# The place of the weight-quantisation adds in the order of the sweep's instructions

**Trace summary.** How to read it: one execution, slowest core, us unless ns; L and a number is a source line. 1 busy time by engine, 2 the same in 40 slices (tenths; PEclk the granted TensorE clock), 3 DMA queues, 4 the chain that set the end, 5 groups by cost and what they waited for, 6 DMA issues and landing times.

```text
span 2336.3 us, 17907 instructions; the slowest of 8 cores (2316.6 to 2336.3 us)
## 1 busy us (share of the span) xinstructions
PE 1438.2 (62%) x5961; PEld 571.6 (24%) x5961; DVE 701.9 (30%) x1363; ACT 681.6 (29%) x641; POOL 10.1 (0%) x19
## 2 busy tenths in 40 slices
PE   0154677676774534242457615788888888628999
PEld 0011222222222211011112202333333333203444
DVE  0011322322223333333332322454545455300111
ACT  0000032233223353535420011556565555400000
POOL 0000000000000000000000000000000000000000
PEclk9987876766566756565666757899999999858999
DMA  8631044334434536455410096212121212185554
GB/s 118 95 60 35 13 158 171 135 121 171 155 108 141 181 135 220 150 201 188 163 63 27 27 183 136 71 52 82 41 82 41 81 41 68 37 161 135 144 146 133
DMA packets 309130, 261.32 MB, mean 112 GB/s; under 512 B 262640, under 2 KB 262768, under 8 KB 305776
## 3 DMA queue, kind: packets, MB, share of 16 engines
q10 hardware_dynamic: 144384, 132.13, 19.6%
q1 hardware_dynamic: 160160, 117.55, 16.3%
q0 software_dynamic: 4496, 10.50, 3.4%
HBM read 159.50 MB, written 69.21 MB: 98 GB/s over the span
## 4 chain that ended last, share of the span: by engine, by line
PE 42%; DMA 19%; DVE 10%; ACTq 9%; ACT 9%; issue 5%; SPq 3%; DVEq 2%; POOLq 0%
ACTq L68 9%; PE pbA L541 8%; PE pbA L1005 7%; PE pbV L1014 6%; PE pbV L1160 5%; PE pbA L1160 5%; DMA pchunk<-wg 3%; DMA pchunk<-wu 3%; PE pbV L541 3%; DMA pchunk<-wd 3%; PE pbA L250 3%; DMA wfqT<-s_wfq 3%; DMA wdT<-s_dq 3%; ACT tq L1056 2%; ACT hqb L1060 2%
## 5 line engine op out<-in xcount | busy, mean ns | idle before, releaser
L1005 PE MATMUL pbA<-wgT,aq2T 128*128 128x512 bf16 x1024 | 271.0, 411 | 125.4 <-ACT silu_b L1020 57.1
L1014 PE MATMUL pbV<-wuT,aq2T 128*128 128x512 bf16 x1024 | 251.5, 388 | 36.8 <-DMA wuT<-s_uq 36.8
L541 PE MATMUL pbA<-wckT,xrT 128*128 128x512 bf16 x512 | 208.6, 581 | 30.6 <-DVE xrT L609 30.6
L1028 DVE SCALAR_TENSOR_TENSOR hmid<-pbV,smal,silu_b 128x512 f32<-128x512 f32 x128 | 96.1, 751 | 318.3 <-ACT silu_b L1020 203.6
L603 PE MATMUL pbtr<-identb,xr_buf 128*128 128x128 bf16 x256 | 32.4, 307 | 237.6 <-DVE xr_buf L597 237.6
L1005 PEld LDWEIGHTS pbA<-wgT,aq2T 128*128 128x128 bf16 x1024 | 102.8, 103 | 267.8 <-issue 168.6
L1160 PE MATMUL pbA<-wdT,hqT 128*128 128x512 bf16 x512 | 125.1, 396 | 70.2 <-DMA wdT<-s_dq 70.2
L1014 PEld LDWEIGHTS pbV<-wuT,aq2T 128*128 128x128 bf16 x1024 | 102.8, 100 | 170.7 <-issue 58.8
L541 PE MATMUL pbV<-wvT,xrT 128*128 128x512 bf16 x512 | 136.9, 416 | 0.0
L404 ACT ACTIVATE pp<-pchunk 128x4096 f32<-128x4096 f32 x24 | 86.8, 3617 | 168.9 <-DMA pchunk<-wg 59.7
L1020 ACT ACTIVATE silu_b<-pbA,smal 128x512 f32<-128x512 f32 x128 | 88.0, 687 | 128.3 <-PE pbA L1005 82.4
(11 more groups left out here) (135 smaller groups left out, 1266.3 us busy)
## 6 DMA issues: line engine op xcount, KB each, us to landing
pchunk<-wg ACTq DMA_DIRECT2D x16, 2048.0 KB, 12.0
pchunk<-wu ACTq DMA_DIRECT2D x16, 2048.0 KB, 11.2
pchunk<-wd ACTq DMA_DIRECT2D x16, 2048.0 KB, 9.4
xt_buf<-x_own SPq DMA_DIRECT2D x32, 512.0 KB, 5.9
s_hq<-hqb SPq DMA_DIRECT2D x16, 1024.0 KB, 6.6
s_gq<-pwq SPq DMA_DIRECT2D x8, 1024.0 KB, 10.1
xt_buf<-x_oth SPq DMA_DIRECT2D x16, 512.0 KB, 12.3
s_uq<-pwq SPq DMA_DIRECT2D x8, 1024.0 KB, 9.5
```

What stands on the lines that cost most here:

```text
L541: vlast = pe(lambda e, h=h, c=c, pb=pb, XRT=XRT, wT=wT: e.matmul(pb[:, 512 * h:512 * h + 512], XRT[:, c * 128:(c + 1) * 128], wT[:, c * D ...
L1005: vG = pe(lambda e, c=c, oc=oc, gp=gp, s=s: e.matmul(gp[:, 0:512], aq2T[:, s * D + c * 128:s * D + (c + 1) * 128], wgT[:, c * DI + 512 * o ...
L1014: vU = pe(lambda e, c=c, oc=oc, up_=up_, s=s: e.matmul(up_[:, 0:512], aq2T[:, s * D + c * 128:s * D + (c + 1) * 128], wuT[:, c * DI + 512 ...
L1028: e.scalar_tensor_tensor(hmid[:, oc * 512:(oc + 1) * 512], up_[:, 0:512], smal[:, sm + 6:sm + 7], silu_b[:, ss * 512:(ss + 1) * 512], op0= ...
```

**Starting point.**

| | before |
|---|---|
| time, median of 2 runs (us) | 2337.33 (2335.7 to 2338.96) |
| the profiled execution's own time (us) | 2337.88 |
| its span on the slowest core, 7 (us) | 2336.3 |
| busy PE / DVE / ACT (us) | 1438.2 / 701.9 / 681.6 |
| stretch 735 to 1195 us (prep2 tiles): PE / DVE / ACT busy (us) | 178.88 / 145.95 / 199.99 |
| the same stretch: granted clock, DMA share, GB/s | 0.63, 0.48, 172 |
| stretch 260 to 735 us (prep1 tiles): PE / DVE / ACT busy (us) | 343.21 / 136.61 / 126.60 |
| stretch 1195 to 1345 us (last sweep tiles): PE / DVE / ACT busy (us) | 96.46 / 51.38 / 9.66 |
| cores' spans (us) | 2316.6 to 2336.3 |

**Task.**

```python
q = softmax((h @ Wq.T + bq) @ Wfq.T + bfq); k = softmax((h @ Wk.T + bk) @ Wfk.T + bfk)
v = h @ Wv.T + bv                       # h = layernorm(x), 4 x 4096 x 1024
scores = q k^T per head (16 heads); probs = scores / sum(scores); ctx = probs v
x = x + ctx
wq_ = clip(round(w / mean|w|), -1, 1) * mean|w|        # for w_gate, w_up, w_down
aq  = clip(round(a * 127/max|a|), -128, 127) * max|a|/127
x = x + bitlinear(silu(bitlinear(ln(x), w_gate)) * bitlinear(ln(x), w_up), w_down)
```

**Modification.** The adds of a tile's chunks were emitted at the end of the tile's iteration, after the chunks' signs. Now the loop emits the adds that are still due ahead of the iteration's signs, so those of chunks k and k+1, whose signs stand in iteration t, come in iteration t + 1, after that tile's other DVE work and ahead of the signs of chunks k+2 and k+3. The argument `upto` has the value that the function used already.

```diff
--- before.py
+++ after.py
@@ -516,8 +516,11 @@
                           e.dma_start(sl_(sdram.ap()), dst_(pwq, s)),
                           waits=[("cDV", vW)])
 
-    def prep2_drain_adds():
-        while p2a[0] < p2s[0]:
+    p2s_hist = [0]
+
+    def prep2_drain_adds(upto=None):
+        tgt = p2s[0] if upto is None else upto
+        while p2a[0] < tgt:
             emit_prep2_add(p2a[0])
             p2a[0] += 1
 
@@ -682,6 +685,7 @@
             if t == 0:
                 dbg_store("eqT0", eqt_st[:, 0:D], [("cDV", evtr_state[0])])
 
+        prep2_drain_adds(upto=p2s[0])
         for _ in range(2):
             if prep_i < len(prep_chunks):
                 emit_prep1(prep_i)
@@ -696,7 +700,6 @@
                 if p2l[0] < NP2 and p2l[0] - p2s[0] < 2:
                     emit_prep2_load(p2l[0])
                     p2l[0] += 1
-        prep2_drain_adds()
 
     while prep_i < len(prep_chunks):
         emit_prep1(prep_i)
```

**Forecast.** It took a loop through all engines, 37.5 us per period in twelve tiles, as the bound. Cutting it to 30.5 us saves 7 us in eleven to twelve periods, about 80 us: 2260 us, range 2232 to 2295.

**Effect.** Run time went down by 5.0%.

The changed kernel takes 2216.48 us (median of 9 runs) against 2336.02 us (8 runs of the kernel before): ratio 0.9495, 95% interval 0.9474 to 0.9516. That is about 118 us less by the ratio, and 119.5 us by the two medians. It is clearly faster, and by more than the forecast range allowed.

A forecast was written before the change was run, and what follows sets the result against it.

The forecast's parts named there:

- That removes the 13.4 us: Between a tile's last sign pass and its K Exp: Exp follows the signs at once, saving 13.4 us.
- Most of the 2 us in which DVE waited for the V projection: On DVE in each sign period: most of a 2 us wait for the V projection goes away.
- The next sign pass starts after 10.5 us: From the signs' end through statistics, small operations and one add to the next sign pass: 10.5 us.
- The second pass waits for the store: Second sign pass writes pwq, awaiting chunk k-2's store, which leaves after the add: starts at 17.8 us instead of 14.3.
- with a median landing of 7.3 us: Store of chunk k-2, from issue to landing: 7.3 us assumed, so the second sign pass starts at 17.8 us.
- so I count 30.5 us: Whole sign period after the change: summed to 29.2 us, counted as 30.5 us, against 37.5 us before.
- the surcharge for contention: Store on the period's path: may take longer when meeting the loads, so 29.2 us was raised to 30.5 us.
- the forecast 80 us: Total saving over the tiles with sign passes: 7 us in each of eleven to twelve periods, about 80 us.
- 7 us saved in each of eleven to twelve periods: Sign periods of tiles 13 to 24: each falls from 37.5 to 30.5 us, about 80 us in all.
- The sweep ends earlier by that, and everything behind it waits for its end: End of the sweep: the saving of about 80 us passes on to everything behind it.
- The way to slower, a store of 15.8 us on the loop: Every store at the 15.8 us maximum: period 37.7 us, under contention 40 us and 2365 us; chance of slower 0.02.

**Why the prediction had the direction right and the size wrong.**

**The main cause.** The forecast was 2260 us (2232 to 2295), and the kernel took 2216.48 us. In each of the twelve tiles with sign passes DVE, whose instructions run in the order of the program, stood at two adds that wait for ACT's signs (15.1 us), and the next tile's scaling, transposes and projections stood behind them. On the slowest core before, PE waited 208.4 us in twelve tiles for the scaled tile. The change puts the adds, whose signs are then long done, behind that work: PE's front runs under ACT's signs, and the K Exp comes 0.6 instead of 13.4 us after the last sign. Core 6, on which both kernels are compared, needs 114.9 us less for these tiles. With the adds moved ahead of the K maximum and the stores still leaving among the chunk loads, the kernel took 2195.92 us, ratio 0.9391; with the stores moved and the adds left where they were, it took 2373.44 us, ratio 1.0158. The gain is the order on DVE, and not the time at which the stores leave. The kernel with the early adds also issued the x load one step earlier, but hardly anything had waited for an x tile (nothing on core 6, 3.4 us in all on the worst core). The Trainium skill, PSUM — Partial Sum Buffer, section Engine vs sequencer instructions, says that the queues of ScalarE, VectorE and GpSimdE are strictly first in, first out; the trace before agrees, where DVE idled 5.28 us ahead of an add while the scaling behind it had its inputs.

**"That removes the 13.4 us"** between the last sign pass and the K Exp. Right. 13.43 us became 0.58 us.

**"Most of the 2 us in which DVE waited for the V projection."** Right. After the change DVE has no idle time before the V scaling in the period at 950 us of core 6, and 0.59 us in the next one.

**"The next sign pass starts after 10.5 us"**, counted from the end of the last one. Nearly. It is 11.4 us (956.62 to 968.01): 0.6 us lie between the last sign and Exp, and 0.3 us in hand-overs that the sum did not hold.

**The second pass waits for the store, "with a median landing of 7.3 us", "so I count 30.5 us".** The step that failed. The wait is there, and its size was wrong: the sum has 7.3 us from the issue of the store to its landing, and 8.6 us with the 1.3 us added for contention, where the second pass starts 4.5 us after the first (968.01 to 972.50). Of these 4.5 us the first pass itself takes 3.7, so the store costs 0.8 us. Three things make up the 4.1 us:

- The median was taken over two kinds of store, and only one is on this path. The second pass waits for the first store of a pair, which took 3.9 to 7.6 us, 6.0 us in the mean, on the slowest core before: 1.3 us of the 4.1. The second store, which left behind two loads of 2 MB, took 11.2 to 15.8 us in eleven of the twelve tiles, but nothing on the new path waits for it.
- These first stores had the loads issued 1.4 us behind them. In the new order a store leaves 11.4 us after the last sign, 11.3 us after the issue of the second of those loads, which lands after 10.8 us, and the store takes 4.4 us: another 1.5 us. The last pair on the slowest core before, when no chunk load was left, shows the same: 3.9 and 4.9 us, where the pair ahead of it took 4.9 and 11.3 us.
- So the surcharge for contention, the last 1.3 us, had the wrong sign: the change moved the stores away from the loads.

The 4.1 us too much, less the 0.9 us too little in the term above, are 3.2 us a tile: the difference of 30.5 us and the 27.3 us that the two periods at 941 and 968 us have in the mean. In twelve tiles it is 38 us, and the forecast 80 us with them come to the measured 118 us. The sum closes so well in part by luck: such periods in all twelve tiles would save 122 us (10.2 us each), two of them save less, as told below, and core 6 measured 114.9 us. With each chunk stored twice the period was 30.5 us, and the kernel took 2251.35 us; the forecast with this period was 2260 us.

**"7 us saved in each of eleven to twelve periods."** The number of periods is right, the saving was 9.6 us in the mean, and they are not all alike. On core 6 the periods that begin with the tiles 14 and 15, which have a Q projection, gained 5.4 and 5.6 us, and the other ten 8.0 to 12.2 (tile 13 has a Q projection too, but no adds are due in it yet). In those two the adds now stand behind the Q part, and the signs behind the adds: from the K Exp to the next sign pass it is 18.3 us (747.26 to 765.58), where it was 12.6 us (758.88 to 771.44).

**"The sweep ends earlier by that, and everything behind it waits for its end."** Right. Tile 31 came 108.5 us sooner on core 6, and the span ended 107.5 us sooner.

**The way to slower, a store of 15.8 us on the loop.** It did not come: the longest landing was 7.3 us on core 6 and 7.5 us on any core. The 15.8 us had been a second store, behind both loads. The store is a real price of this order, though. It has no slack left: with a second copy of every chunk the second pass waited 3.9 instead of 0.8 us in the tile compared, and the kernel took 35 us more (2251.35 less 2216.48).

What stays open: no run moved the x load alone. The waits for x tiles before bound what it could give to 3.4 us, but whether the early adds would do as well without it was not measured.

**What to carry to other kernels.**

An instruction that waits for a slow engine belongs behind everything in its own engine's stream that other engines need next: look for a short operation whose idle time names that engine, and then for who waits for the instruction behind it. Deferring it moves what hangs on it too (here a store that the next pass into the same buffer awaits), so the best place is the earliest one behind the work that must not be held back; placing the adds after the transposed copy (with the x load one step earlier) was 1% faster than placing them at the end. Price the transfer that lands on the new path by what will be in flight at its new time, and by that one transfer: a median over transfers of two kinds, here 3.9 to 7.6 and 11.2 to 15.8 us, is the price of neither.

**What the runs showed of the hardware.**

- The time from issue to landing of the same 1 MB store depended on what was in flight. Gate and up chunks on core 6 before took 5.4 or 5.5 us with two loads of 2 MB issued from 1.4 us behind the store, and 12.1 to 13.2 us with the store issued some 2.5 us behind the second load; after the change, with the loads issued 11 us and more earlier, the first stores of the tiles from 857 us on took 4.4 us (the three ahead of them 5.0, 7.3 and 6.6 us; what slowed these stays open). The last two down chunks before, with no load left, took 3.9 and 5.1 us on core 6, where the pair just ahead took 4.1 and 11.5 us, and 3.9 and 4.9 us on core 7, where it took 4.9 and 11.3 us. A 512 KB x tile issued behind the second store took 13.2 us (median) before and 6.2 us after.
- Shorter landings went with more traffic: in the 160 us from 870 to 1030 us the mean rate of core 6 rose from 192 to 255 GB/s.
- Half of the difference in gain between cores 6 and 7 lies in the last six tiles, where TensorE's granted clock was not the same. After the change core 7 ran them at a mean granted clock of 0.73 (of 2.4 GHz) and 21.4 us a tile (128.6 us from Exp to Exp), and core 6 at 0.65 and 24.3 us (146.1 us), with the same instructions. Both means lie between the two levels of 1.2 and 2.4 GHz. Windows of these tiles, core 7 and then core 6:

```profile
1060.00:1182.00 122.00, 70.64 (x314) 27.03 (x314) 48.86 (x96) 8.46 (x22) 0.00 (x0) 0.73 0.15 50
```

```profile
1070.00:1207.00 137.00, 85.70 (x309) 30.00 (x314) 46.81 (x94) 8.46 (x22) 0.00 (x0) 0.65 0.13 46
```

The columns are the window and its length, then busy time (and instructions) of PE, weight loads, DVE, ACT and POOL, the granted clock, the DMA share and GB/s. PE is busy 70.6 us on the one and 85.7 us on the other. Core 7's span fell by 146.2 us between the two profiled executions and core 6's by 107.5 us; 18.9 us of that difference lie in these six tiles (13.1 us gained on core 7, 5.8 us lost on core 6). What set the clock there was not tried.
